# The layer norm of a sequence tile, spread over three tiles of a software pipeline

## The edit

The layer norm of one tile no longer has its whole chain within one step t. Step t now does the load, scale and sum of one tile (`ln_in`, t = 6 to 12), ReLU, centre and variance of the one before (`ln_mid`, t = 7 to 13), and the scaling and shift of the one before that (`ln_last`, t = 8 to 13 and t = 0). The places within a step move accordingly, and the centring matmul goes from behind unit 5 to behind unit 10, the averaging one from 9 to 13. No operation is added or removed in the loop; ahead of the loop seven tiles are begun where six were (the seventh without its last two operations). The buffers are the same.

```diff
-PE_AT = {0: ["tap0"], 1: ["last3", "tap1"], 2: ["tap2", "tap3"], 3: ["z"], 4: ["project"], 5: ["lnc"], 6: ["bc0"],
-         7: ["dt"], 8: ["sum0", "bc1"], 9: ["lnv"], 11: ["sum1"], 14: ["sum2"]}
-ACT_AT = {0: ["scale_y"], 2: ["cast0"], 3: ["relu"], 4: ["cast1"], 5: ["silu", "u", "z", "exp"], 6: ["evacuate"],
-          7: ["lnc"], 8: ["bc0"], 9: ["dt"], 10: ["dt2", "bc1"], 11: ["lnv"], 13: ["clamp"], 15: ["shift"]}
+PE_AT = {0: ["tap0"], 1: ["last3", "tap1"], 2: ["tap2", "tap3"], 3: ["z"], 4: ["project"], 6: ["bc0"], 7: ["dt"],
+         8: ["sum0", "bc1"], 10: ["lnc"], 11: ["sum1"], 13: ["lnv"], 14: ["sum2"]}
+ACT_AT = {2: ["cast0"], 3: ["relu"], 4: ["cast1"], 5: ["silu", "u", "z", "exp"], 6: ["evacuate"], 7: ["shift"],
+          8: ["bc0"], 9: ["dt"], 10: ["dt2", "bc1"], 11: ["scale_y"], 12: ["lnc"], 13: ["clamp"], 15: ["lnv"]}
 DVE_AT = {3: ["gate"]}
-POOL_AT = {1: ["rest0", "add_x"], 5: ["rest1"], 9: ["over"], 11: ["delta"], 13: ["delta_u", "times_rstd"]}
-SP_AT = {1: ["copy"], 5: ["part0"], 7: ["part1"], 9: ["part2"], 12: ["store"]}
+POOL_AT = {1: ["rest0"], 3: ["times_rstd"], 5: ["rest1"], 9: ["over"], 11: ["delta"], 13: ["delta_u"], 15: ["add_x"]}
+SP_AT = {1: ["copy"], 5: ["part0"], 6: ["ln_load"], 7: ["part1"], 9: ["part2"], 12: ["store"]}
...
-                if not name.startswith("ln") or t == 0 or t >= 8:
+                if not name.startswith("ln") or t >= 7:
                     AT[(t, name)] = len(AT)
...
+        class Norm:
+
+            def __init__(self, p, t, first):
+                self.ahead = False
+                self.k = t - first if t >= first else t - first + ST
+                self.ln = p * KT + (self.k + (KT if t >= first else 0))
+                self.pair = (p + 1) % PAIRS
+                self.out = p * ST + t
...
-                self.has_ln = t == 0 or t >= 8
...
+                self.ln_in = Norm(p, t, 6) if 6 <= t <= 12 else None
+                self.ln_mid = Norm(p, t, 7) if t < 0 or 7 <= t <= 13 else None
+                self.ln_last = Norm(p, t, 8) if t == 0 or t >= 8 else None
...
             for k in range(6):
-                st = Ahead(k)
...
+            for k in range(7):
+                ln = First(k)
+                ln_sum(g, ln)
+                if k < 6:
+                    ln_scale(g, ln)
```

More of the change, by code:

```diff
@@ L316, in build @@
         BC = ["bc0", "bc1"]
-        AHEAD = [(n, k) for k in range(6) for n in ("lnc", "lnv")] + [(n, 0) for n in ["u", "z", "dt"] + BC] + \
+        AHEAD = [(n, k) for k in range(7) for n in ("lnc", "lnv")] + [(n, 0) for n in ["u", "z", "dt"] + BC] + \
             [(n, 1) for n in ("u", "z", "dt")]
@@ L341, in drives, with __init__ @@
             return ps[:, DU_BANK + bank, lo:hi]
+        class Norm:
[5 more added lines that the diff above has]
+                self.out = p * ST + t
+        class First:
+            def __init__(self, k):
+                self.ahead, self.k, self.ln, self.pair, self.out = True, k, k, 0, 0
         class Step:
@@ L370, in two_back @@
                 st = Step(self.p, t if i >= 0 else t - ST)
-                return back, st.next if back.startswith("bc") else st.ln if back.startswith("ln") else st.far
+                return back, st.next if back.startswith("bc") else st.ln_mid.ln if back.startswith("ln") else st.far
         class Ahead:
@@ L379, in __init__ @@
                 self.far, self.far_s, self.far_k, self.far_u, self.far_xn = k, 0, k, UB[k], k + 1
-                self.ln, self.ln_k, self.ln_pair, self.ln_out = k, k, 0, 0
+                self.ln_in = self.ln_mid = self.ln_last = First(k)
             def tmp(self, name):
@@ L435, in pe_task @@
             elif name == "lnc":
-                pe.wait_ge(S["x_relu"], st.ln + 1)
+                pe.wait_ge(S["x_relu"], st.ln_mid.ln + 1)
                 def emit(o):
@@ L440, in pe_task @@
             else:
-                pe.wait_ge(S["squared"], st.ln + 1)
+                pe.wait_ge(S["squared"], st.ln_mid.ln + 1)
                 def emit(o):
@@ L478, in act_task @@
             elif name == "lnc":
-                if not (st.ahead and st.k == 0):
-                    a.wait_ge(S["xn_ready"], st.ln)
+                ln = st.ln_mid
+                if not (ln.ahead and ln.k == 0):
+                    a.wait_ge(S["xn_ready"], ln.ln)
                 a.copy(xcen[:, :], src).then_inc(S["centred"], 1)
@@ L483, in act_task, with ln_load @@
             else:
+                ln = st.ln_mid
                 a.activation(xvar[:, :], src, ACT.Ln, bias=vec_c(5)).then_inc(S["var_copied"], 1)
-                a.wait_ge(S["var_copied"], st.ln + 1)
+                a.wait_ge(S["var_copied"], ln.ln + 1)
                 a.activation(xrstd[:, :], xvar[:, :], ACT.Exp, scale=-0.5).then_inc(S["rstd"], 1)
[L489 to L492, removed]
+        def ln_load(sp, ln):
+            if not (ln.ahead and ln.k == 0):
+                sp.wait_ge(S["x_relu"], ln.ln)
+            a = ln.k * T
@@ L493, in ln_load, with ln_affine, ln_sum @@
             for dst, src in ((lnx, x), (lny, y2)):
                 v = src.rearrange("(g n) c h w -> g (n c) (h w)", n=2)
-                sp.dma_start(dst[:, :], v[st.ln_pair, :, a:a + T]).then_inc(S["ln_loaded"], 16)
-        def ln_affine(a, st):
-            a.wait_ge(S["ln_loaded"], (st.ln + 1) * 32)
+                sp.dma_start(dst[:, :], v[ln.pair, :, a:a + T]).then_inc(S["ln_loaded"], 16)
+        def ln_affine(a, ln):
+            a.wait_ge(S["ln_loaded"], (ln.ln + 1) * 32)
             a.activation(lny[:, :], lny[:, :], ACT.Identity, bias=col(SHIFT2), scale=col(SCALE2)).then_inc(S["y_scaled"], 1)
-        def ln_sum(g, st):
-            g.wait_ge(S["y_scaled"], st.ln + 1)
+        def ln_sum(g, ln):
+            g.wait_ge(S["y_scaled"], ln.ln + 1)
@@ L503, in ln_sum, with ln_relu, ln_scale @@
             g.tensor_tensor(lnx[:, :], lnx[:, :], lny[:, :], ALU.add).then_inc(S["x_summed"], 1)
[L505 to L508, removed]
+        def ln_relu(a, ln):
+            a.wait_ge(S["x_summed"], ln.ln + 1)
+            if not (ln.ahead and ln.k == 0):
+                a.wait_ge(S["centred"], ln.ln)
             a.activation(xres[:, :], lnx[:, :], ACT.Relu).then_inc(S["x_relu"], 1)
-        def ln_scale(g, st):
-            g.wait_ge(S["rstd"], st.ln + 1)
+        def ln_scale(g, ln):
+            g.wait_ge(S["rstd"], ln.ln + 1)
@@ L513, in ln_scale, with ln_shift @@
             g.tensor_tensor(xcen[:, :], xcen[:, :], xrstd[:, :], ALU.mult).then_inc(S["scaled"], 1)
[L515 to L519, removed]
+        def ln_shift(a, ln):
+            a.wait_ge(S["scaled"], ln.ln + 1)
+            if not ln.ahead:
+                a.wait_ge(S["out_mm"], ln.out + 2)
+            k = ln.k * T + 3
             a.activation(xn[:, k:k + T], xcen[:, :], ACT.Identity, bias=vec_c(1), scale=vec_c(0)).then_inc(S["xn_ready"], 1)
@@ L779, in _ @@
             sp.dma_start(wc[:, :], pack_c).then_inc(pack_in, 16)
-            for k in range(6):
-                ln_load(sp, Ahead(k))
+            for k in range(7):
+                ln_load(sp, First(k))
             st = Ahead(0)
@@ L791, in _ @@
                     tile, ub, s, k, par, before, img = ended(p, t)
-                    if st.has_ln:
-                        ln_load(sp, st)
                     for j in range(UN):
@@ L798, in _ @@
                                 copy_delta(sp, st)
+                            elif name == "ln_load":
+                                if st.ln_in:
+                                    ln_load(sp, st.ln_in)
                             elif name == "store":
@@ L868, in _ @@
                                 conv_tap(pe, st, int(name[3:]))
-                            elif st.has_ln or not name.startswith("ln"):
+                            elif st.ln_mid or not name.startswith("ln"):
                                 pe_task(pe, st, name)
@@ L985, in _ @@
             a.wait_ge(S["ready"], 4)
-            for k in range(6):
-                st = Ahead(k)
[L988 to L992, removed]
+            for k in range(7):
+                ln = First(k)
+                ln_affine(a, ln)
+                ln_relu(a, ln)
+                act_task(a, Ahead(k), "lnc")
+                act_task(a, Ahead(k), "lnv")
+                if k < 6:
+                    ln_shift(a, ln)
             for k in range(2):
@@ L1027, in _ @@
                             elif name == "scale_y":
-                                if st.has_ln:
-                                    ln_affine(a, st)
+                                if st.ln_in:
+                                    ln_affine(a, st.ln_in)
                             elif name == "relu":
-                                if st.has_ln:
-                                    ln_relu(a, st)
+                                if st.ln_mid:
+                                    ln_relu(a, st.ln_mid)
                             elif name == "shift":
-                                if st.has_ln:
```

(10 more changed lines are left out.)

## The computation

```python
# x: (32, 64, 56, 56)
xf = x.reshape(B, C, L).transpose(0, 2, 1)                 # C = 64, L = 3136
mu = xf.mean(-1, keepdims=True)
var = ((xf - mu) ** 2).mean(-1, keepdims=True)
xn = (xf - mu) / jnp.sqrt(var + EPS) * ln_g + ln_b         # the layer norm
chunks = xn.reshape(B, L, 4, C // 4).transpose(2, 0, 1, 3).reshape(4 * B, L, C // 4)
y = chunks + _mamba(chunks, ...)    # h = h * exp(delta * A) + (delta * u) * B;  y = sum over n of h * C, n = 16
```

## Baseline

| | |
|---|---|
| median of 3 runs | 9415.61 us (9406.84 to 9419.84) |
| the profiled execution | 9422.56 us, span 9419.6 us, mean granted TensorE clock 0.869 |
| busy, TensorE | 7733.7 us (82%) |
| busy, VectorE | 6595.7 us (70%) |
| busy, ScalarE | 5400.0 us (57%) |
| busy, GpSimd | 5115.0 us (54%) |

### Profiler output for the unedited kernel

How to read it: one execution, slowest core, us unless ns; L and a number is a source line. 1 busy time by engine, 2 the same in 40 slices (tenths; PEclk the granted TensorE clock), 3 DMA queues, 4 the chain that set the end, 5 groups by cost and what they waited for, 6 DMA issues and landing times.

```text
span 9419.6 us, 132034 instructions
## 1 busy us (share of the span) xinstructions
PE 7733.7 (82%) x30601; PEld 4129.2 (44%) x30601; DVE 6595.7 (70%) x9126; ACT 5400.0 (57%) x9444; POOL 5115.0 (54%) x3388
## 2 busy tenths in 40 slices
PE   9977777777777777777787777777778999999996
PEld 9962222222222222222222222222224899959996
DVE  7748898898988989889898998989882122211222
ACT  0237777777777777777777777777770133201332
POOL 0007788887877878788787887878770000000000
PEclk9988788888878888788888888888888999999998
DMA  9646565665656556565565665655551000030002
GB/s 177 167 115 172 154 171 158 168 165 156 171 158 166 163 157 168 156 167 161 163 168 156 167 164 160 170 158 168 160 164 58 18 0 0 18 86 0 0 0 55
DMA packets 1108311, 1201.77 MB, mean 128 GB/s; under 512 B 460432, under 2 KB 1094800, under 8 KB 1107344
## 3 DMA queue, kind: packets, MB, share of 16 engines
q1 hardware_dynamic: 871568, 1117.24, 43.7%
q10 hardware_dynamic: 236032, 77.08, 3.5%
HBM read 961.04 MB, written 155.41 MB: 119 GB/s over the span
## 4 chain that ended last, share of the span: by engine, by line
PE 38%; issue 22%; DVE 16%; POOL 9%; ACT 8%; DVEq 1%; ACTq 1%; DMA 0%; POOLq 0%; SPq 0%
PE ps L921 18%; DVE ps L631 11%; PE ps L908 5%; DVE da L647 5%; POOL prod L658 4%; PE ps L226 3%; PE ps L417 3%; PE ps L669 3%; ACT da L621 2%; POOL dlt L551 2%; PE ps L431 2%; ACT L1020 1%; ACT L1018 1%; POOL lnx L503 1%; PE ps L666 1%
## 5 line engine op out<-in xcount | busy, mean ns | idle before, releaser
L658 POOL TENSOR_TENSOR prod<-da,bsp 128x896 f32<-128x896 f32 x1792 | 3439.5, 1927 | 1040.9 <-PE ps L669 702.7
L647 DVE TENSOR_TENSOR_SCAN da<-da,ps 128x449 f32<-128x449 f32 (+1 forms) x3584 | 3863.2, 1078 | 0.0
L631 DVE TENSOR_TENSOR ps<-ps,bsp 128x448 f32<-128x448 f32 x3585 | 2198.4, 613 | 767.7 <-PE ps L615 741.6
L621 ACT ACTIVATE da<-da,nega 128x448 f32<-128x448 f32 x3588 | 2257.6, 662 | 56.6 <-issue 48.1
L615 PE MATMUL ps<-stack,seld 96*128 96x448 bf16 x3587 | 1440.2, 416 | 810.3 <-DVE da L647 765.0
L921 PE MATMUL ps<-pv,ws 128*128 128x224 f32 x8800 | 1695.2, 355 | 9.4 <-ACT pv L1083 7.1
L921 PEld LDWEIGHTS ps<-pv,ws 128*128 128x128 f32 x8800 | 1660.2, 189 | 45.0 <-issue 7.7
L669 PE MATMUL ps<-prod,wc 128*32 128x448 f32 x7200 | 1405.8, 686 | 191.7 <-POOL prod L658 191.1
L615 PEld LDWEIGHTS ps<-stack,seld 96*128 96x128 bf16 x3587 | 356.1, 101 | 2335.9 <-DVE da L647 2016.8
L1247 DVE SCALAR_TENSOR_TENSOR pv<-ps,R 128x224 f32<-128x224 f32 x880 | 422.3, 480 | 1282.1 <-PE ps L921 1282.1
L417 PE MATMUL ps<-xn,wtap 128*128 128x448 f32 x1808 | 1017.3, 671 | 3.5 <-ACT bsp L477 3.5
(11 more groups left out here) (119 smaller groups left out, 7227.7 us busy)
## 6 DMA issues: line engine op xcount, KB each, us to landing
da<-delta_copy SPq DMA_DIRECT2D x3595, 224.0 KB, 3.5
stack<-parts SPq DMA_DIRECT2D x2700, 28.0 KB, 2.3
delta_copy<-dlt SPq DMA_DIRECT2D x225, 224.0 KB, 2.9
lnx<-in_x SPq DMA_DIRECT2D x118, 224.0 KB, 3.0
lny<-y_nchw SPq DMA_DIRECT2D x118, 224.0 KB, 4.1
x_column_pairs<-otile SPq DMA_DIRECT2D x225, 116.0 KB, 3.3
xpad<-x_column_pairs SPq DMA_DIRECT2D x32, 812.0 KB, 4.4
xpad<-in_x SPq DMA_DIRECT2D x64, 392.0 KB, 6.6
```

Source lines behind the costliest of these rows:

```text
L621: a.activation(elements(j, st.t), elements(j, st.t), ACT.Exp, scale=nega[:, j:j + 1])\
L631: v.tensor_tensor(du, du, bsp[:, st.t % 2, 0, :], ALU.mult).then_inc(S["dbu_done"], 1)
L647: v.tensor_tensor_scan(a, a, d, start, ALU.mult, ALU.add).then_inc(S["scan_done"], 1)
L658: g.tensor_tensor(prod[:, j % 8:j % 8 + 2, :], da[:, j:j + 2, lo:lo + T], bsp[:, st.t % 2, 1:2, :].to_broadcast([P, 2, T]), ALU.mult).then ...
```

## Measured

New time over old: 0.9657, so faster.

The changed kernel takes 9091.2 us (median of 4 runs, 9087.5 to 9091.7) where the kernel before takes 9412.9 (4 runs): 0.9657 of it, 95% interval 0.964 to 0.9674. The prediction was 8895 us, between 8820 and 9070: right way, too far. Against the 9415.6 us on record for the kernel before, the gain is 324 us. Executions that fell in a slower state, at a lower granted clock (0.78 and 9531.6 us in one of the two runs with the first cut undone), are left out of every time here.

What follows compares the result with a forecast made beforehand. Waits between engines bound layer norm steps; without them all steps near VectorE's 25.4 us, 355.6 a pair plus 8: 363.6, 33.0 less, 528 in 16 pairs. Less 8 for the prologue: 9415.6 - 520 = 8895 us, between 8820 and 9070.

Steps and rivals of the forecast that it cites:

- The direction: Whole kernel: the change makes it faster, chance 0.95; within 0.2% 0.02, slower 0.03.
- waits between engines and no full engine: Steps with layer norm: 30.00 us long, VectorE busy only 25.24, so bound by waits between engines.
- for what stays: Each pair of the loop: 8 us added for nearly full GpSimd and ScalarE, the averaging matmul and the loop's boundary.
- VectorE sets the end: Steps without layer norm: VectorE is busy 24.97 of 25.40 us and so bounds them.
- the listed waits: Layer norm steps, per 100 us: VectorE 15.1 for spreading, GpSimd 18.9 for sums, ScalarE 16.3 for rstd product; should largely go.
- The averaging matmul that waits for the squares: TensorE's queue: late squares on ScalarE hold up spreads and sums as before, seven steps: about 9440 us; slower 0.03.
- GpSimd and ScalarE nearly full: Layer norm steps: GpSimd busy 23.63 and ScalarE 22.80 within 25.4 us, part of the 8 us a pair.
- The prologue: Ahead of the loop: the seventh tile gives back some 8 us.

Runs made afterwards that it cites:

- the first cut undone: Changed kernel with load, scaling and sum put back into the same step as ReLU, centre and variance; last cut and late matmul places kept: 9145.2 us, single run.
- the fastest version: Kernel with all layer norm operations out of the chain and GpSimd's rest one product earlier, plus ScalarE's ReLU ahead of Ln and Exp: 8697.5 us.

## Afterwards

### Why the prediction was wrong

**The direction, and that waits between engines and no full engine held the steps with layer norm: right.** A step with layer norm took 30.0 us, with no engine busy for more than 25.24 of them; the same work, placed otherwise, took 28.4 us in the changed kernel and 24.70 to 25.70 in the steps t = 8 to 12 of the fastest version (8697.5 us).

**The main cause of the 324 us gained is where the centring matmul went, not the spreading over three tiles as such.** With the centring alone put back at its old place (TensorE unit 10 to 5, ScalarE 12 to 7) the changed kernel took 9291.8 us (9276.2 and 9307.3) instead of 9091.2, so this one move is worth some 200 us. The side matmuls use two banks in turn. At its old place the centring result held the bank that the dt matmul (of softplus) wanted two results later, so TensorE stood until ScalarE had made the squares, with VectorE's spreads and GpSimd's sums behind it: on the mean for 3.2 us a step with the centring alone put back, and for 1.6 in the kernel before, whose centring had already waited 2.5 us for u. And the centred copy and the squares came ahead of the softplus that GpSimd waits for. No run parts these two effects. The two cuts (load, scaling and sum a step earlier; product with rstd and shift a step later) without new places for the two matmuls gave 116 us together (9302.5). The first cut alone gave 103 us (9315.7), the last alone 54 (9364.9). By the order of the operations it is the last cut that lets the centring go so late: in the kernel before, product with rstd and shift had still to follow it in the same step. No run tried the late place without the cuts.

**The step that failed is the 8 us a pair set down "for what stays".** The prediction took every step to VectorE's 25.4 us, 355.6 a pair, and added 8 for nearly full engines, the averaging matmul and the loop's boundary. What stayed was 19.8 us (375.4 - 355.6), nearly all of it in the seven steps t = 7 to 13 (18.5). It had been sized by how full each engine is, and by waits that would go. What it missed is a chain that closes once a step over two engines: ScalarE's second cast, silu, softplus; GpSimd's difference; ScalarE's clamp; GpSimd's delta and delta*u; ScalarE's first cast; GpSimd's rest; and again the second cast. Once round it takes 25.3 us in a plain step and 28.05 in the step t = 10 of the changed kernel, without slack: an engine in it is either busy with what stands in its order or idle and waiting for the chain, as GpSimd for 1.50 us before the difference and ScalarE for 1.75 before the second cast. The change left the sum (1.10 us), the shift (0.55), and scaling, copy and squares (1.11 net) inside it. Two runs show that it is the place and not the load: with GpSimd's sum left out, which stands in the chain, the kernel took 8973.0 us, 118 less; with GpSimd's product with rstd left out, of the same length on the same engine but outside the chain, 9084.5, 7 less. And with all layer norm operations moved out of the chain, none left out, it took 8811.6 us, with steps with layer norm of 25.1 to 25.9 us but for the last (26.7).

**"VectorE sets the end" of a plain step: nearly, and not quite.** VectorE is busy for 24.97 of 25.40 us there, but the chain held the step. With GpSimd's rest of the cast taken one product earlier, on top of the version with all layer norm operations out of the chain, plain steps fell from 25.38 to 24.76 us and the kernel from 8811.6 to 8727.0.

**That the step falls to VectorE's time once the listed waits go: wrong.** The last cut alone takes ScalarE's 5.5 us of waiting for the product with rstd out of 112 steps, some 600 us of waiting, and gives 54 us. In its place ScalarE waited 4.0 us a time for the load of y, which had mostly landed unnoticed while it waited for the product, and GpSimd's own products delayed the rest (first cast to rest 0.63 to 1.92 us).

**The averaging matmul that waits for the squares: seen, and harmless in the changed kernel.** TensorE waited up to 2.6 us for it, 10.1 us in five steps, as the prediction had feared. Put two units later, where TensorE no longer waits, it left the time at 9106.7 us, 15 more, which is about what the kernel before moved between the two timings (9412.9 and 9425.8). It is not harmless everywhere: with the chain relieved, ScalarE waits for this matmul, and taking ReLU ahead of that wait brought 8727.0 down to 8697.5 us.

**GpSimd and ScalarE nearly full: no cost.** The fastest kernel has a step with layer norm in which GpSimd is busy for 24.88 of 25.39 us.

**The prologue** was priced at 8 us for the seventh tile and cost 12.4 (first scan at 726.0 us before, 738.4 after).

What stays open: why the last step of a pair keeps 27.4 us in the fastest kernel; no run took the loop's own turn apart. The first cut's share depends on the rest: 103 us alone, about 54 with the other two parts in place, the latter from a single run; no run moved the load alone. And the granted TensorE clock rose with the gain, from 0.87 to 0.91 (0.89 with the centring put back), so a part of the 201 us may come from matmuls that ran less often at the lower of its two levels. It cannot be what parts 9091.2 from 8697.5 us, for both kernels were granted 0.91.

### What to carry to other kernels

When a repeating step is longer than the busy time of its fullest engine, follow the hand-overs once round the step before pricing anything. If a chain leaves engine A and comes back to it, the step cannot be shorter than everything that stands between its links in the engines' orders, and side work belongs where an engine waits for that chain, not between two of its links. The sum of the segments is always the step's length; look for the chain whose hand-overs have no slack, and test it by leaving out one operation inside it and an equal one outside. A wait that disappears is worth only what the next wait behind it leaves, a load's too, so price a placement by the segment of the chain that it shortens. And look at who needs the buffer of a side result: the Trainium skill, page "Perfetto Trace Analysis", section "Optimizing Tensor Performance", advises that matmul groups rotate through different banks so that one is emptied while the next is computed; this case's trace agrees, and adds that with two banks a result that is emptied late stops the one two places on, here for up to 3.3 us.

### What the runs showed of the hardware

The chain has two table loads of ScalarE in it, for silu and back, of 1.28 us each in the trace (3234.23 and 3236.61 us of the changed kernel), so 2.56 of its 25.3 us are table loads. The Trainium skill, page "ScalarE: Activation LUTs", section "What ACT_TABLE_LOAD costs", gives some 1283 ns for one, and as much again and more for a drain at each switch. On the load the trace agrees; of the drain it shows nothing, for the instruction behind each of the two loads starts 0.02 us after the load's end (3235.53 and 3237.91 us), and the load 0.01 or 0.02 after the end of the one ahead.

VectorE's pair of instructions for a unit follows at 1.51 us wherever it does not wait, in the kernels here, with GpSimd busy for 85% or 98% of the time beside it (21.59 of 25.29 us, 24.88 of 25.39). What differed between 9415 and 8697 us was where VectorE had to wait: in the step t = 10 it was idle for 5.6 us in some five places before, for 2.9 in the changed kernel and for 0.7 in the fastest (mean over pairs 2 to 15, idle stretches over 0.15 us).
